# Attention on one core: value products and row sum products of a step side by side

## The chip, the cores and the metric

One core of one Trainium2 chip runs the whole program. The engines named here are TensorE (PE, its weight loads PEld), VectorE (DVE), ScalarE (ACT), GpSimd (POOL) and SyncE (SP), which issues most of the DMAs. The metric is the device time of one execution in microseconds (us); the median of several runs counts.

## The reference, cut to what matters

One transformer layer with modulation, four batches of 1024 rows, 512 wide: normed and modulated rows go through causal attention with 16 heads of 32, are added to the input, normed again and go through a mixture of 64 experts (6 for each row) and a shared expert. The change touches the attention alone:

```python
Q = (X @ Wq.T + bq).reshape(B, S, H, d_head) * scale
K = (X @ Wk.T + bk).reshape(B, S, H, d_head) * scale
V = (X @ Wv.T + bv).reshape(B, S, H, d_head)
scores = jnp.einsum('bqhd,bkhd->bhqk', Q, K)
scores = jnp.where(causal[None, None], scores, -jnp.inf)
attn = jax.nn.softmax(scores.astype(jnp.float32), axis=-1)
out = jnp.einsum('bhqk,bkhd->bqhd', attn, V).reshape(B, S, D)
```

## The kernel before, in words

A loop runs over the four batches; after it come the routed experts. Every engine has its own instruction list, written out by hand, and takes it strictly in order; semaphores (the calls of `need`) tie the lists together. Nothing is planned at run time.

Within a batch, attention goes over four groups of four heads (`NG`, `GH`). For a group the queries and keys stand in SBUF as stacks of 97 rows: high and low parts, so that one matmul gives a product of nearly full precision, and a row for the negated maximum of each query. So scores come out of the matmul with their maximum already taken off, and the maxima must be known beforehand. They come from a first pass.

First pass (`unit`, L1470; `unit_max`, L1136): 48 units a group. A unit is one matmul of a query tile (128 rows) with up to 512 keys into one of three PSUM banks; VectorE adds the causal mask and takes the maximum of each row. Unit n waits until VectorE is done with unit n-3. The units of group g+1 run between the products of group g (those of group 0 during the projections). The widths of the 48 units, in order: 12 of 512; 4 of 384; 4 of 512; 4 of 256; 4 of 512; 4 of 128; 4 of 512; 4 of 384; 4 of 256; 4 of 128. At the end the maxima are negated, turned by TensorE (`turn_max`), and go into the stack by a DMA.

Second pass, 12 steps a group (`STEPS`). A step is one chunk of 512 queries (c is 0 or 1) against one tile of 128 keys: four key tiles for the first chunk, eight for the second. In steps 1 to 3 and 9 to 11 the columns ahead of the diagonal are left out, so these steps are 384, 256 and 128 columns wide; all others are 512 wide. Steps 0 to 3 and 8 to 11 contain the diagonal, and each of their scores has a second, short matmul with the mask. For each step:

- `score` (L1487), four times, one for each head: keys times queries into one of three PSUM banks in turn. A score waits until ScalarE is done with the score three before it.
- ScalarE writes the exponential of each score into `p_buf`, which holds two steps (L847).
- `weigh` (L1503) with bank 0: four matmuls, one for each head, values times exponentials, accumulated over the steps into 32 rows each of one PSUM bank. With bank 1: the same with a matrix of ones instead of the values, which gives the row sums. In fp32 each of these is two passes, so the profile has eight matmul records for each `weigh`. The two of a step read the exponentials of the step before.

After the last step of a chunk ScalarE copies outputs and sums out of PSUM (L475), and VectorE takes 1/sum in four links and later makes the high part of the normed output (`sum_step`, `out_high`); these stand in VectorE's list at fixed places among the maxima of the units. In groups 1 to 3 the second chunk of the group before is treated there as well.

How many units a step takes is fixed by `share_units`: 5, 4, 4, 3, 5, 6, 8, 5 and 8 in steps 0 to 8 and none in steps 9 to 11. `more_units(PARTS[i])` issues units up to that share of the step's own. In the last group there are no units. In step 9 (`TURN`) the maxima of the next group are turned.

Of the kernel before, what the change touches and what calls it, by code (L numbers as in the profile page):

```python
# [78 lines left out]
PARTS = (0.2, 0.4, 0.8)  # L79
# [172 lines left out]
def build(nc, x, wqkvo, bq, bk, bv, bo, gate_w, bias, w_gu, w_dn, ws_gu, ws_dn, c_t, wmod, out):  # L252
# [10 lines left out]
    with ctx:  # L263
# [165 lines left out]
        def need(eng, name, n):  # L429

            eng.wait_ge(s[name], n)
# [983 lines left out]
        def _(pe):  # L1415
# [30 lines left out]
            def body(it):  # L1446
# [23 lines left out]
                def unit(g, u):  # L1470
                    i, kc, j, w = UNITS[u]
                    n = g * DPG + u
                    if u == 0:
                        pe.wait_ge(s_stk[g % 3], 128 * (g // 3 + 1))
                    if n >= 3:
                        need(pe, "df", n - 2)
                    elif n == 0:
                        need(pe, "key", 1)
                    pe.matmul(unit_bank[n % 3][:, 0:w], q_stk[g % 3][0:STK, j, i * P:i * P + P],  # L1479
                              k_stk[g % 3][0:STK, j, kc * CH:kc * CH + w], start=True, stop=True).then_inc(s["dq"], 1)  # L1480

                def turn_max(g):
                    n = g * DPG + NU
                    need(pe, "negm", g + 1)
                    pe.transpose(unit_bank[n % 3][0:GH * NT, 0:P], negm[:, :], ident[:, :]).then_inc(s["dq"], 1)

                def score(g, st, j):  # L1487

                    c, kt, q0 = STEPS[st]
                    if st == 0 and j == 0:  # L1490
                        pe.wait_ge(s["m"], 16 * (g + 1))
                    v = GH * (g * NS + st) + j
                    if v >= 3:
                        need(pe, "ex", v - 2)
                    last = pe.matmul(score_bank[v % 3][:, q0:CH], k_stk[g % 3][0:STK, j, kt * P:kt * P + P],  # L1495
                                     q_stk[g % 3][0:STK, j, c * CH + q0:(c + 1) * CH], start=True, stop=True,
                                     skip_group_check=True)
                    if kt * P >= c * CH:
                        last = pe.matmul(score_bank[v % 3][:, q0:q0 + P], ident_b[:, :], mask_t[:, :], start=False,  # L1499
                                         stop=True, skip_group_check=True)  # L1500
                    last.then_inc(s["st"], 1)

                def weigh(g, st, bank):  # L1503

                    c, kt, q0 = STEPS[st]
                    need(pe, "ex", GH * (g * NS + st) + GH)
                    if bank == 0 and kt == 0 and g * NC + c >= 1:
                        need(pe, "od", g * NC + c)
                    first, final = kt == 0, kt == (c + 1) * CH // P - 1
                    for j in range(GH):  # L1510
                        h = GH * g + j
                        lhs = v_rows[:, kt, h * DH:(h + 1) * DH] if bank == 0 else ones[:, :]
                        last = pe.matmul(pC[j * DH:(j + 1) * DH, bank, q0:CH], lhs, p_buf[:, st % 2, j, q0:CH],  # L1513
                                         start=first, stop=final, skip_group_check=True)
                    if bank:
                        last.then_inc(s["pv"], 1)
# [21 lines left out]
                for g in range(NG):  # L1538
                    done = [0]
                    for st in range(NS):  # L1540
                        n = SHARE[st] if g + 1 < NG else 0

                        def more_units(part, n=n, st=st, g=g, done=done):


                            upto = sum(SHARE[:st]) + (n + EARLY if g + st == 0 else round(n * part)) if n else 0
                            while done[0] < upto:
                                unit(g + 1, done[0])
                                done[0] += 1

                        if g + st == 0:
                            more_units(1)
                        score(g, st, 0)
                        more_units(PARTS[0])
                        score(g, st, 1)
                        score(g, st, 2)
                        more_units(PARTS[1])
                        if st:
                            weigh(g, st - 1, 0)
                        score(g, st, 3)  # L1560
                        more_units(PARTS[2])
                        if st == TURN and g + 1 < NG:
                            more_units(1)
                            turn_max(g + 1)
                        if st:
                            weigh(g, st - 1, 1)
                        more_units(1)
                    weigh(g, NS - 1, 0)
                    weigh(g, NS - 1, 1)
# [64 lines left out]
                end_of_batch(pe, "pe")  # L1634

            batches(pe, body)

            turn_keys(s["val_last"], s["vt_last"])
# [102 lines left out]
```

## Time and profile before

| | us |
|---|---|
| Median of 3 runs | 2136.38 (2132.69 to 2136.63) |
| Profiled execution, first to last instruction (span; the page gives no other time of it) | 2135.2 |
| TensorE busy | 1743.3 |
| VectorE busy | 1357.5 |
| ScalarE busy | 753.2 |
| GpSimd busy | 483.0 |

Busy time is summed over all stages, and these have different bounds; matmuls are pipelined, so two of them overlap in the records, and the distance from start to start tells more than the duration. The attention of the first batch runs from about 185 to 357 us; the page shows the granted clock of TensorE in 40 slices of the span, in tenths of full speed.

```profile
PE   4399998879999987999998789998806777777875
DVE  3556877755687875668787566878684444454443
ACT  2314554231455323145531314552103333343332
PEclk9699999899999998999999999999957878798777
```

The slices with eights and nines for PE hold the projections and the attention of the four batches; the last quarter of the span is the routed experts.

### The profile page before, as it was taken

The page shows a single profiled execution, that of the slowest core. Times are in us where ns is not written, and L with a number is a line of the kernel's source. Part 1 is how long each engine was busy: PE and PEld are TensorE (multiplying, and loading weights), DVE is VectorE, ACT ScalarE, POOL GpSimd, SP SyncE. Part 2 cuts the span into 40 slices and gives each one's busy share as a digit, 9 for nine tenths or more (in the row PEclk, how much of TensorE's full clock was granted, in tenths as well). Part 3 has the DMA queues.
Part 4 walks back from the last instruction along what each step waited for, and adds up shares of the span by engine and source line. Part 5 has one row for each costly group of instructions (what it writes and reads, how often), then busy time and mean ns, then how long its engine had stood idle before and what let it go on. Part 6 is the DMA issues. An engine that isn't in the chain of part 4 may idle for free. (4 is left out here: it accounts for less than half of the span.)

```text
span 2135.2 us, 28747 instructions
## 1 busy us (share of the span) xinstructions
PE 1743.3 (82%) x9301; PEld 1055.7 (49%) x9301; DVE 1357.5 (64%) x3430; ACT 753.2 (35%) x1440; POOL 483.0 (23%) x476
## 2 busy tenths in 40 slices
PE   4399998879999987999998789998806777777875
PEld 0275444667544566744456674445604444444443
DVE  3556877755687875668787566878684444454443
ACT  2314554231455323145531314552103333343332
POOL 2000102410001331000133000013303444444443
PEclk9699999899999998999999999999957878798777
DMA  8684213148322214833321573421135777787774
GB/s 353 261 220 128 61 71 110 65 169 213 105 61 108 87 49 184 213 90 81 112 78 45 195 202 81 121 75 75 59 102 144 200 194 194 199 215 209 202 188 94
DMA packets 105408, 299.57 MB, mean 140 GB/s; under 512 B 23591, under 2 KB 24243, under 8 KB 99223
## 3 DMA queue, kind: packets, MB, share of 16 engines
q1 hardware_dynamic: 94012, 271.17, 40.4%
q0 software_dynamic: 11264, 26.75, 7.0%
q8 instruction: 71, 1.16, 0.2%
q14 instruction: 61, 0.49, 0.1%
HBM read 221.85 MB, written 75.47 MB: 139 GB/s over the span
## 5 line engine op out<-in xcount | busy, mean ns | idle before, releaser
L1141 DVE CUSTOM_DVE_ANT_0 pD<-pD,mask 128x512 f32<-128x512 f32 (+3 forms) x512 | 284.5, 577 | 86.6 <-PE pD L1479 83.5
L847 ACT ACTIVATE p_buf<-pA 128x512 f32<-128x512 f32 (+3 forms) x512 | 242.4, 498 | 225.9 <-PE pA L1499 137.9
L722 POOL TENSOR_TENSOR od<-od,tmp 128x512 f32<-128x512 f32 x32 | 41.1, 1283 | 902.0 <-DVE tmp L1172 902.0
L1495 PE MATMUL pA<-q_stk,k_stk 97*128 97x512 f32 (+3 forms) x512 | 199.1, 413 | 1.6 <-ACT p_buf L847 1.6
L1479 PE MATMUL pD<-k_stk,q_stk 97*128 97x512 f32 (+3 forms) x512 | 189.3, 389 | 2.8 <-DVE mx L1141 2.3
L1433 PE MATMUL pA<-wgs,gt 128*96 128x384 f32 x768 | 173.2, 382 | 9.7 <-DVE gt L1377 9.7
L1141 DVE CUSTOM_DVE_ANT_0 pB<-pB,mask 128x512 f32<-128x512 f32 (+3 forms) x256 | 149.3, 583 | 47.9 <-PE pB L1479 46.0
L777 POOL DMA_INDIRECT out<-ye,ids x64 | 117.9, 1842 | 245.7 <-DVE ye L1370 200.8
L1513 PE MATMUL pC<-p_buf,v_rows 128*32 128x512 f32 (+3 forms) x1536 | 166.6, 506 | 2.0 <-ACT od L475 2.0
L1513 PE MATMUL pC<-p_buf,ones 128*32 128x512 f32 (+3 forms) x1536 | 164.8, 501 | 0.0
L847 ACT ACTIVATE p_buf<-pB 128x512 f32<-128x512 f32 (+3 forms) x256 | 124.2, 485 | 100.7 <-PE pB L1499 96.9
L1495 PEld LDWEIGHTS pA<-q_stk,k_stk 97*128 97x128 f32 x512 | 100.0, 198 | 114.8 <-ACT p_buf L847 96.1
L1662 PE MATMUL pC<-wed,hte 97*96 97x512 f32 x256 | 154.0, 733 | 0.6 <-ACT hte L891 0.6
L1433 PEld LDWEIGHTS pA<-wgs,gt 128*96 128x96 f32 x768 | 138.5, 188 | 23.0 <-DVE gt L1377 10.2
L1646 PE MATMUL pB<-ident,gath 96*128 96x96 f32 x256 | 42.4, 301 | 122.1 <-DMA gath<-htab,idg 122.1
L1370 DVE SCALAR_TENSOR_TENSOR ye<-pC,gath,gbs 96x512 f32<-96x512 f32 x64 | 47.8, 747 | 142.8 <-ACT gbs L885 112.2
L1479 PEld LDWEIGHTS pD<-k_stk,q_stk 97*128 97x128 f32 x512 | 97.2, 195 | 69.2 <-DVE mx L1141 47.6
L1382 DVE TENSOR_TENSOR wgs<-weg,wgs 128x1536 fp32r<-128x1536 f32 x64 | 111.7, 1745 | 13.8 <-DMA oh<-ohb 11.6
L1479 PE MATMUL pB<-k_stk,q_stk 97*128 97x512 f32 (+3 forms) x256 | 99.8, 390 | 19.6 <-DMA k_stk<-scr_row 15.3
L1141 DVE DVE_READ_ACCUMULATOR2_ANT mx<- 128x1 f32 x768 | 108.6, 141 | 0.0
L898 ACT ACTIVATE wgs<-weg 128x1536 fp32r<-128x1536 f32 x64 | 94.4, 1475 | 36.1 <-DMA weg<-in_w_gu 36.1
L1495 PE MATMUL pB<-q_stk,k_stk 97*128 97x512 f32 (+3 forms) x256 | 103.2, 403 | 0.0
(229 smaller groups left out, 3367.8 us busy)
## 6 DMA issues: line engine op xcount, KB each, us to landing
weg<-in_w_gu SPq DMA_DIRECT2D x64, 768.0 KB, 6.1
q_stk<-scr_qk SPq DMA_DIRECT2D x48, 512.0 KB
k_stk<-scr_qk SPq DMA_DIRECT2D x48, 512.0 KB
wed<-in_w_dn SPq DMA_DIRECT2D x64, 384.0 KB, 4.4
scr_qk<-hi_s SPq DMA_DIRECT2D x64, 256.0 KB, 2.1
scr_qk<-lo_s SPq DMA_DIRECT2D x64, 256.0 KB, 2.3
x_rows<-in_x SPq DMA_DIRECT2D x10, 1024.0 KB, 8.1
wq<-scr_w SPq DMA_DIRECT2D x10, 1024.0 KB, 6.4
```

What stands on the lines that cost most here:

```text
L777: pool.indirect_dma_start(out, bass.IndirectOffsetOnAxis(ap=ids[r][:, :], axis=0), ye[r % 2][:, :], None, compute_op=ALU.add).then_inc(s[" ...
L847: act.activation(p_buf[:, st % 2, j, q0:CH], score_bank[v % 3][:, q0:CH], ACT.Exp).then_inc(s["ex"], 1)
L898: act.activation(wgs[0][r % 2][:, :, :], weg[r % 4][:, :, :], ACT.Copy).then_inc(s["wgh"], 1)
L1141: dve.tensor_tensor_reduce(unit_bank[n % 3][:, 0:w], unit_bank[n % 3][:, 0:w], mask[:, x0:x0 + w], 1.0, -3e38, ALU.add, ALU.max, mx[:, j, ...
L1370: dve.scalar_tensor_tensor(out=ye[r % 2][:, :], in0=pC[0:CAP, r % 2, :], scalar=gath[r % 4][:, bass.ds(e + D, 1)], in1=gbs[r % 2][:, :], o ...
L1382: dve.tensor_tensor(wgs[1][r % 2][:, :, :], weg[r % 4][:, :, :], wgs[0][r % 2][:, :, :].bitcast(F32), ALU.subtract).then_inc(s["wgl"], 1)
L1433: last = pe.matmul(dst, lhs(a, k), rhs(b, k), start=t == 0, stop=t == len(terms) - 1)
L1479: pe.matmul(unit_bank[n % 3][:, 0:w], q_stk[g % 3][0:STK, j, i * P:i * P + P], k_stk[g % 3][0:STK, j, kc * CH:kc * CH + w], start=True, st ...
L1495: last = pe.matmul(score_bank[v % 3][:, q0:CH], k_stk[g % 3][0:STK, j, kt * P:kt * P + P], q_stk[g % 3][0:STK, j, c * CH + q0:(c + 1) * CH ...
L1513: last = pe.matmul(pC[j * DH:(j + 1) * DH, bank, q0:CH], lhs, p_buf[:, st % 2, j, q0:CH], start=first, stop=final, skip_group_check=True)
L1646: last = pe.transpose(pB[:, r % 2, k * CAP:(k + 1) * CAP], gath[r % 4][:, k * P:k * P + P], ident[0:CAP, 0:CAP])
L1662: last = pe.matmul(pC[0:CAP, r % 2, :], hte[r % 2][:, k, :], wed[r % 4][:, k, :], start=k == 0, stop=k == 1)
```

## The change

In a step the value products stood between the third and the fourth score, and the row sum products behind the fourth score and most of the step's units. Now the row sum products follow the value products at once, and both stand ahead of the fourth score. The second part of the step's units moves from behind the third score to ahead of it. No instruction is added or removed, and the lists of the other engines stay as they are.

```diff
                         score(g, st, 0)
                         more_units(PARTS[0])
                         score(g, st, 1)
+                        more_units(PARTS[1])
                         score(g, st, 2)
-                        more_units(PARTS[1])
                         if st:
                             weigh(g, st - 1, 0)
+                            weigh(g, st - 1, 1)
                         score(g, st, 3)
                         more_units(PARTS[2])
                         if st == TURN and g + 1 < NG:
                             more_units(1)
                             turn_max(g + 1)
-                        if st:
-                            weigh(g, st - 1, 1)
                         more_units(1)
                     weigh(g, NS - 1, 0)
                     weigh(g, NS - 1, 1)
```

## Rows read from the trace of the kernel before

**Rows 1.** The page's first part, busy time and share of each engine.

```profile
PE 1743.3 (82%) x9301; PEld 1055.7 (49%) x9301; DVE 1357.5 (64%) x3430; ACT 753.2 (35%) x1440; POOL 483.0 (23%) x476
```

**Rows 2.** Eight stretches, group 1: length; busy PE, PEld, DVE, ACT, POOL; clock, DMA share, GB/s.

```profile
235.63:239.98 4.35, 4.35 (x29) 1.74 (x28) 3.68 (x13) 1.32 (x5) 0.00 (x0) 1.00 1.04 223
239.98:243.28 3.30, 3.30 (x29) 1.62 (x28) 2.86 (x10) 0.98 (x4) 1.29 (x1) 1.00 1.03 207
243.28:246.51 3.23, 3.23 (x27) 1.73 (x26) 2.53 (x9) 1.49 (x5) 1.02 (x1) 1.00 0.69 155
246.51:249.43 2.92, 2.92 (x26) 1.73 (x26) 2.65 (x11) 2.51 (x5) 0.28 (x1) 1.00 0.00 0
249.43:254.04 4.61, 4.61 (x29) 2.08 (x28) 3.63 (x14) 2.76 (x6) 0.00 (x0) 1.00 0.00 0
254.04:258.67 4.63, 4.63 (x28) 2.14 (x27) 4.28 (x18) 2.18 (x5) 0.00 (x0) 1.00 0.00 2
258.67:263.30 4.63, 4.63 (x31) 1.96 (x30) 4.28 (x17) 2.44 (x5) 1.65 (x2) 1.00 0.00 0
263.30:267.41 4.11, 4.11 (x31) 1.86 (x30) 2.56 (x16) 1.76 (x5) 0.93 (x1) 1.00 0.02 4
```

**Rows 3.** Order of time on TensorE, group 1: start us, duration us, line, operands.

```profile
235.20 0.51 PE L1479 MATMUL pD<-k_stk,q_stk 97*128 97x512 f32 x1 [0.16 <-DVE mx L1141]
...
249.43 1.07 PE L1513 MATMUL pC<-p_buf,v_rows 128*32 128x512 f32 x8
250.43 0.50 PE L1495 MATMUL pB<-q_stk,k_stk 97*128 97x512 f32 x1
250.76 0.52 PE L1479 MATMUL pD<-k_stk,q_stk 97*128 97x256 f32 x2
...
252.77 0.39 PE L1495 MATMUL pA<-q_stk,k_stk 97*128 97x512 f32 x1
253.00 0.39 PE L1479 MATMUL pD<-k_stk,q_stk 97*128 97x512 f32 x1
```

**Rows 4.** Order of time on VectorE, group 1, maxima of units.

```profile
235.01 0.13 DVE L1141 DVE_READ_ACCUMULATOR2_ANT mx<- 128x1 f32 x1
...
251.08 0.43 DVE L1141 CUSTOM_DVE_ANT_0 pD<-pD,mask 128x256 f32<-128x256 f32 x1 [0.89 <-PE pD L1479]
...
251.43 0.73 DVE L1141 CUSTOM_DVE_ANT_0 pD<-pD,mask 128x512 f32<-128x512 f32 x1
...
252.08 0.73 DVE L1141 CUSTOM_DVE_ANT_0 pB<-pB,mask 128x512 f32<-128x512 f32 x1
```

**Rows 5.** Order of time on TensorE, end of group 0.

```profile
230.03 0.41 PE L1513 MATMUL pC<-p_buf,v_rows 128*32 128x128 f32 x8
230.25 0.40 PE L1513 MATMUL pC<-p_buf,ones 128*32 128x128 f32 x8
230.58 0.50 PE L1495 MATMUL pA<-q_stk,k_stk 97*128 97x512 f32 x1
```

**Rows 6.** Order of time on TensorE, group 3.

```profile
341.60 1.07 PE L1513 MATMUL pC<-p_buf,v_rows 128*32 128x512 f32 x8
342.59 0.50 PE L1495 MATMUL pA<-q_stk,k_stk 97*128 97x512 f32 x1
343.02 1.06 PE L1513 MATMUL pC<-p_buf,ones 128*32 128x512 f32 x8
...
355.33 0.33 PE L1495 MATMUL pB<-q_stk,k_stk 97*128 97x128 f32 x1
```

**Rows 7.** Order of time on ScalarE, group 3, exponentials.

```profile
343.13 0.60 ACT L847 ACTIVATE p_buf<-pA 128x512 f32<-128x512 f32 x1 [0.32 <-PE pA L1495]
...
350.33 0.49 ACT L847 ACTIVATE p_buf<-pA 128x384 f32<-128x384 f32 x1 [0.80 <-PE pA L1499]
...
353.38 0.38 ACT L847 ACTIVATE p_buf<-pA 128x256 f32<-128x256 f32 x1 [0.72 <-PE pA L1499]
...
355.76 0.28 ACT L847 ACTIVATE p_buf<-pB 128x128 f32<-128x128 f32 x1 [0.62 <-PE pB L1499]
```

## The prediction, made before the changed kernel ran

> **What bounds the kernel now.** I read the page's engine shares first [rows 1]: TensorE 82% of the span, VectorE 64%, ScalarE 35%. Shares over the span settle nothing, so next I cut the attention of one head group into stretches and asked for each engine's busy time in them [rows 2]. I call the four value products of step k V(k), the four row sum products R(k), the scores of a step s0 to s3, the first-pass units u0 to u47 of a group, and block Bk the stretch from V(k) to V(k+1). The eight rows are B0 to B7 of group 1 in the first batch. In each, TensorE is busy for the whole stretch and its granted clock is 1.00, the upper level; VectorE is busy 26.47 of the 31.78 us that they sum to, so it has 5.31 us left. TensorE's order is the bound here, but VectorE is close behind, and what matters is whether its spare time stays usable. So I went on to the order of time on TensorE [rows 3] and on VectorE [rows 4], then to the places where value and sum products already stand together [rows 5], and to the exponentials of the last group, where no units fill the gaps [rows 6, 7].
>
> Two rules of the code are needed. A unit's matmul waits until the unit three before it has been reduced by VectorE (three banks); a score waits for the exponential of the score three before it (three banks). TensorE runs in order, so what waits holds up all behind it.
>
> **What the change removes.** Where R follows V at once, V of 128 columns takes 0.22 us from start to start; from R to a score it is 0.33 [rows 5]. So leaving the weighing costs 0.11. Entering costs about 0.10: score to R is 0.43 [rows 6], score to unit, with the same 0.33 matmul after a weighing, is 0.33 [rows 3]. The first unmasked 512 product after a weighing takes 0.33 against 0.23 in a run of them [rows 3], another 0.10 where that place goes away. A 512 weighing takes 1.00 [rows 3], so I take V to R as 1.00 - 0.11 = 0.89; the widest pair in one piece that rows 5 show is 128 wide, so the other end is 1.00 (no saving). Removed per merged pair: 0.21 to 0.31. Merged pairs: steps 1 to 10 of each group, 10 x 16 groups = 160. Step 11 gives nothing: R(10), V(11) and R(11) already stand together, and afterwards V(10) and R(10) stand together and s3 cuts them from V(11).
>
> The Trainium skill, "TensorEngine Tiling (Array Packing)", Key Properties, says that changing the tiling mode drains TensorE. The 0.11 and 0.10 above agree with it; by that rule alone the sum would be a plain gain (a rival below). Its section on the PSUM bottleneck warns the other way: packing speeds up TensorE and not whoever empties PSUM. The sum by that second rule is the one that follows.
>
> **What it moves: the units.** Before, a weighing of 1.00 us stands twice in each step with units on both sides, so VectorE works through the three banks during each. Afterwards one weighing of 1.89 us has no unit in it, and all units of a block stand between s3 and the next s2. VectorE runs dry in the weighing, and then TensorE runs into the three-bank wait, since a 512 unit costs VectorE 0.65 and TensorE 0.23.
>
> Worked for B4, time 0 at V(4): R 0.89, s3 1.89, u23 2.23 (0.34 after s3). VectorE starts it 0.32 later, as 250.76 to 251.08 shows [rows 3, 4]: 2.55. u23 (256 wide) takes 0.35, each 512 unit 0.65 [rows 4]: u23 to u26 end at 2.90, 3.55, 4.20, 4.85. The block now has seven units (u23 to u29) before s2, and u29 waits for u26. The release comes 0.14 (the accumulator read) plus 0.05 later, as the read at 235.01 and the unit at 235.20 show [rows 3, 4]: 5.04. u29 takes 0.16, s2 to V 0.32: B4 = 5.52 against 4.61 now [rows 2], +0.91. Without the wait it would be 4.30.
>
> The others the same way; VectorE's 384 and 128 units are estimated as linear in width from rows 4 (0.51, 0.25).
> - B3: VectorE still has u17 until 1.44, then u18 and u19 until 2.74; u22 starts at 2.93, s2 0.22 later, V 0.32 after it: 3.47 against 2.92, +0.55 (2.51 without the wait).
> - B5: u30 starts on VectorE at 2.49; u30, u31, a 0.34 link of the 1/sum chain, u32, u33 end at 4.60; u36 at 4.79, then 0.28 + 0.32: 5.39 against 4.63, +0.76 (4.30).
> - B6: u37 from 2.61, three units of 384 end at 4.11; u42 at 4.30, then 0.60: 4.90 against 4.63, +0.27 (4.33).
> - B7: u43 from 2.67, u44 ends at 3.27; u47 at 3.46, then 0.16 and three masked scores with the step into V, 1.01: 4.63 against 4.11, +0.52 (3.84).
> - B0 to B2 have four, three and four units, few enough for the three banks: no new wait, -0.30, -0.14 and -0.27.
>
> B3 to B7 sum to +3.01 a group, of which the waits for VectorE are 4.63 and the removed switches -1.62. B0 to B2 sum to -0.71. In groups 1 and 2 the unit ahead of B0 waits for VectorE already (235.20 [rows 3]); s2 with its mask now comes behind it instead of ahead: +0.25.
>
> A cross-check: VectorE's dry times in the eight blocks come to about 8.0 us by the same working. Its 26.47 of work plus these is 34.5, against 31.78 + 3.01 - 0.71 = 34.1.
>
> **What it moves: the exponentials.** The next s2 waits for the exponential of s3, and R no longer stands between. From a 512 s3: 0.54 to ScalarE's start (342.59 to 343.13), 0.60, 0.05 = 1.19 [rows 6, 7]; the scores on the way take 0.33 + 0.23 + 0.23 = 0.79. With units between it is hidden; where there are none (the last steps of each group and all of group 3) 0.40 is waited and 0.31 saved: +0.09. For 384 and 256 (0.49 and 0.38 on ScalarE) wait and saving cancel to within 0.1. The block into step 4 of group 3 gains 0.23; the next waits for ScalarE's copy of the outputs in any case. B0 to B9 of group 3 then sum to about zero, and B8 and B9 of the others too.
> B10 loses: V(11) now follows s3 of step 11 at once and needs its exponential: 0.43 (355.33 to 355.76) + 0.28 + 0.05 + 0.10 for entering = 0.86, where 0.33 is the score's own: +0.53, in all 16 groups [rows 6, 7].
>
> Other queues: in step 9 the turned maxima move behind R, so their copy and DMA have one weighing less until the next group's first score; B9, B10 and most of B8, over 5 us by the working above, still cover them, so I cost it at nothing (uncovered, it would show as a wait of the next group's first score). No DMA changes its place on SP or POOL, and what ScalarE waits for from the weighing comes earlier.
>
> **Sum.** Twelve groups with units: 12 x (3.01 - 0.71) = 27.6; ahead of B0, 8 x 0.25 = 2.0; B10, 16 x 0.53 = 8.5; the rest about +0.3. Together +38.4 us. The span of the profiled execution is 2135.2, and the page has no longer time for it; the median of the runs is 1.2 above. 2136.4 + 38.4 = 2174.8.
>
> **Rivals.**
> - *VectorE keeps up* (the other side). Mechanism: the waits for the unit three before, in B3 to B7. If they cost nothing, a group gains 0.71 + 1.62 and loses 0.53: 12 x -1.80 + 2.0 + 2.4 = -17, 2119. It decides from the point where those waits sum to less than 1.4 us a group, where I work out 4.63. For it: VectorE has 5.31 us left in these stretches. Against: that time lies inside the weighing, where there is nothing to reduce. 0.13.
> - *The switches alone count*: all 160 merges gain 0.25 and no exponential is waited for either: -40, 2096. This is the drain rule of the Trainium skill taken alone. Against: B10's wait follows from rows 6 and 7 directly. 0.03.
> - *The two cancel*: the waits are 1.1 to 1.8 us a group, 2136 within 0.2%. 0.08.
> - *The pair saves nothing inside*: V to R stays 1.00 for all widths: +0.11 x 160 = +18 on the forecast, 2192. For it: no wide pair is seen in one piece. Against: rows 5. 0.08.
> The order of TensorE's queue is the program's, so the change does what it says.
>
> **How the numbers follow.** My forecast has 0.68, with a range of its own of 2155 to 2190 (wake-up and start times wrong by 0.1 us in each of 5 x 12 blocks and 16 ends is about 8 us; B3 and B7 rest on backlogs carried over from the block before, another 10). The range of the whole: 2128 to 2195, which leaves out the two gaining rivals (0.16) and little at the top. About 0.2% (4.3 us) is what a measurement can tell from no change. Slower: 0.68 + 0.08, and a little of the cancelling case, 0.77; same 0.08; faster 0.15.
>
> **What would show it.** Right: sixteen records of V and R in one piece, about 1.9 us at 512; gaps on TensorE ahead of units ended by VectorE's maxima, largest ahead of the last units of a block; VectorE idle over 1 us once in each block; B4 near 5.5 and B10 near 1.9 us; an idle time of 0.4 us ahead of V(11) ended by the exponential. Wrong: units that start without a gap after s3, a VectorE with no longer idle times than now, or a lower granted clock in the blocks, for which I have no price.

## The result, and the profile after

The changed kernel takes 2167.97 us in the median of 4 runs (2165.22 to 2170.09), the kernel before 2136.51. The ratio is 1.0145, with a 95% interval of 1.0124 to 1.0166: slower by 31 us, where 38 were forecast (2174.8). The span of the profiled execution went from 2135.2 to 2163.5 us.

The page's first part of the changed kernel, to set beside [rows 1]: the same instructions, less busy time on TensorE and VectorE, and a longer span. So the time did not go into work but into waiting between instructions.

```profile
span 2163.5 us, 28747 instructions
PE 1733.4 (80%) x9301; PEld 1067.7 (49%) x9301; DVE 1347.9 (62%) x3430; ACT 757.2 (35%) x1440; POOL 487.3 (23%) x476
```

The blocks B0 to B10 of group 1 after the change (length; busy time of TensorE, weight loads, VectorE, ScalarE, GpSimd; clock, DMA share, GB/s). The first eight answer to [rows 2].

```profile
238.78:242.91 4.13, 4.13 (x30) 1.93 (x29) 3.04 (x11) 1.75 (x4) 0.00 (x0) 1.00 1.04 223
242.91:245.86 2.95, 2.95 (x28) 1.71 (x27) 2.57 (x8) 1.13 (x4) 1.28 (x1) 1.00 1.05 211
245.86:248.87 3.01, 3.01 (x26) 1.74 (x25) 2.38 (x11) 1.60 (x5) 0.35 (x1) 1.00 0.71 155
248.87:252.22 3.35, 3.24 (x27) 1.76 (x26) 3.35 (x13) 2.95 (x6) 0.94 (x1) 1.00 0.03 10
252.22:257.75 5.53, 5.22 (x28) 2.10 (x27) 3.57 (x15) 2.47 (x5) 0.00 (x0) 1.00 0.00 0
257.75:263.08 5.33, 5.05 (x29) 2.10 (x28) 4.09 (x19) 2.35 (x5) 0.02 (x1) 1.00 0.01 2
263.08:267.96 4.88, 4.69 (x30) 2.28 (x29) 4.03 (x16) 2.29 (x5) 1.58 (x2) 1.00 0.00 0
267.96:272.56 4.60, 4.19 (x31) 2.04 (x30) 2.65 (x17) 1.81 (x5) 0.98 (x1) 1.00 0.00 0
272.56:275.90 3.34, 3.31 (x27) 1.46 (x26) 0.82 (x2) 1.69 (x5) 0.00 (x0) 1.00 0.02 5
275.90:278.59 2.69, 2.59 (x26) 1.34 (x25) 2.55 (x7) 1.21 (x5) 0.00 (x0) 1.00 0.03 6
278.59:280.36 1.77, 1.40 (x20) 0.68 (x19) 1.70 (x4) 0.56 (x2) 0.00 (x0) 1.00 0.00 0
```

B0 to B2 became shorter (4.35, 3.30, 3.23 before), B3 to B7 longer (2.92, 4.61, 4.63, 4.63, 4.11 before); the clock stayed at its upper level, 1.00, in all. The same lengths recur within 0.03 us in the other groups with units and in all four batches, but for B0 of a batch's first group. In B0 to B7 VectorE's busy time leaves 8.10 of 33.78 us, where it left 5.31 of 31.78 [rows 2]. In the profiled executions the attention of the four batches, from the first to the last value product of each, takes 699.2 us for 667.6 before: 31.6 more, the whole of the loss. What lies outside is 3 us shorter there.

One long block shows how. TensorE in B4 of the changed kernel, every record (the last line is the first half of V(5)):

```profile
252.22 1.06 PE L1513 MATMUL pC<-p_buf,v_rows 128*32 128x512 f32 x8
253.10 1.04 PE L1513 MATMUL pC<-p_buf,ones 128*32 128x512 f32 x8
254.07 0.50 PE L1495 MATMUL pB<-q_stk,k_stk 97*128 97x512 f32 x1
254.41 0.51 PE L1479 MATMUL pD<-k_stk,q_stk 97*128 97x256 f32 x2
254.76 0.40 PE L1479 MATMUL pB<-k_stk,q_stk 97*128 97x512 f32 x1
255.27 0.50 PE L1479 MATMUL pD<-k_stk,q_stk 97*128 97x512 f32 x1
255.61 0.39 PE L1495 MATMUL pA<-q_stk,k_stk 97*128 97x512 f32 x1
255.92 0.49 PE L1479 MATMUL pD<-k_stk,q_stk 97*128 97x512 f32 x1
256.57 0.33 PE L1479 MATMUL pB<-k_stk,q_stk 97*128 97x128 f32 x1 [0.15 <-DVE mx L1141]
256.73 0.45 PE L1495 MATMUL pA<-q_stk,k_stk 97*128 97x512 f32 x1
257.21 0.33 PE L1479 MATMUL pD<-k_stk,q_stk 97*128 97x128 f32 x1
257.38 0.45 PE L1495 MATMUL pB<-q_stk,k_stk 97*128 97x512 f32 x1
257.75 0.64 PE L1513 MATMUL pC<-p_buf,v_rows 128*32 128x512 f32 x4
```

V to R is 0.88 and R to the score 0.97, so the joined weighing takes 1.85 us for 2.00 in two. Then the units (L1479) come: the first three (u23 to u25, two of them in the row at 254.41) start within 0.35 us, and from the fourth on each starts 0.51 to 0.65 us after the one ahead of it, where a 512 product in a run takes 0.23. VectorE beside it, the maxima of the units:

```profile
252.24 0.47 DVE L1141 CUSTOM_DVE_ANT_0 pB<-pB,mask 128x256 f32<-128x256 f32 x1
252.62 0.14 DVE L1141 DVE_READ_ACCUMULATOR2_ANT mx<- 128x1 f32 x1
254.72 0.43 DVE L1141 CUSTOM_DVE_ANT_0 pD<-pD,mask 128x256 f32<-128x256 f32 x1 [1.96 <-PE pD L1479]
255.07 0.14 DVE L1141 DVE_READ_ACCUMULATOR2_ANT mx<- 128x1 f32 x1
...
257.02 0.14 DVE L1141 DVE_READ_ACCUMULATOR2_ANT mx<- 128x1 f32 x1
```

It is done with the last unit of the block before 0.5 us into the weighing and idle for 1.96 us; before, its longest idle time in this stretch was 0.89 [rows 4]. Then it is busy to the end, and TensorE follows it: the unit at 255.27 (u26) starts 0.06 after the read at 255.07 ends (0.14 long), the unit at 257.21 (u29) 0.05 after the one at 257.02 ends.

### The profile page after: what moved, and what is told of

The parts are those of the page before. It is cut to its first block and busy times, and to the rows that moved or that the text cites. A ratio compares the mean times of both kernels' runs of the same rounds, so it can differ in the third digit from the quotient of the medians.

```text
span 2163.5 us, 28747 instructions
## 1 busy us (share of the span) xinstructions
PE 1733.4 (80%) x9301; PEld 1067.7 (49%) x9301; DVE 1347.9 (62%) x3430; ACT 757.2 (35%) x1440; POOL 487.3 (23%) x476
## 5 line engine op out<-in xcount | busy, mean ns | idle before, releaser
L1479 PE MATMUL pD<-k_stk,q_stk 97*128 97x512 f32 (+3 forms) x512 | 191.3, 396 | 15.4 <-DVE mx L1141 9.7
L1433 PE MATMUL pA<-wgs,gt 128*96 128x384 f32 x768 | 167.7, 373 | 9.8 <-DVE gt L1377 9.7
L1479 PEld LDWEIGHTS pD<-k_stk,q_stk 97*128 97x128 f32 x512 | 96.9, 195 | 66.7 <-DVE mx L1141 57.6
L1479 PE MATMUL pB<-k_stk,q_stk 97*128 97x512 f32 (+3 forms) x256 | 101.3, 396 | 25.9 <-DMA k_stk<-scr_row 16.1
```

The costliest lines, as they stand in the source:

```text
L1433: last = pe.matmul(dst, lhs(a, k), rhs(b, k), start=t == 0, stop=t == len(terms) - 1)
```

## The experiments

Theory A is the prediction's: VectorE runs dry in the joined weighing, then TensorE waits at the three unit banks; a smaller part of the loss is the wait of V(11) for an exponential. Rival X puts the loss down to the exponentials (the next s2 waits for the one of s3), rival Y to the joined weighing itself. Block lengths of group 1 in all kernels, as distances of the value products' starts in the traces (us; "lead" is the distance from V(11) of the group before to V(0); the two kernels with six score banks in group 3 keep in group 1, within 0.05, the lengths of the kernels they are built on):

| kernel | lead | B0 | B1 | B2 | B3 | B4 | B5 | B6 | B7 | B8 | B9 | B10 |
|---|---|---|---|---|---|---|---|---|---|---|---|---|
| before | 5.60 | 4.35 | 3.30 | 3.23 | 2.92 | 4.61 | 4.63 | 4.63 | 4.11 | 3.42 | 2.66 | 1.36 |
| changed | 5.86 | 4.13 | 2.95 | 3.01 | 3.35 | 5.53 | 5.33 | 4.88 | 4.60 | 3.34 | 2.69 | 1.77 |
| row sums moved alone | 5.62 | 4.01 | 2.96 | 2.90 | 3.17 | 5.26 | 5.12 | 4.92 | 4.60 | 3.34 | 2.69 | 1.77 |
| units moved alone | 5.86 | 4.29 | 3.29 | 3.23 | 3.15 | 4.89 | 4.83 | 4.56 | 4.11 | 3.43 | 2.66 | 1.35 |
| changed, cheap maxima | 5.33 | 3.96 | 2.96 | 2.88 | 2.83 | 4.62 | 4.86 | 4.48 | 4.46 | 3.34 | 2.69 | 1.77 |
| before, cheap maxima | 5.08 | 4.35 | 3.29 | 3.23 | 2.93 | 4.54 | 4.65 | 4.59 | 4.11 | 3.43 | 2.66 | 1.35 |
| changed, last step as before | 5.84 | 4.13 | 2.96 | 3.02 | 3.35 | 5.55 | 5.31 | 4.89 | 4.60 | 3.34 | 2.69 | 1.35 |
| joined in steps 1 to 3 alone | 5.61 | 4.01 | 2.96 | 2.90 | 3.17 | 4.62 | 4.65 | 4.60 | 4.12 | 3.42 | 2.66 | 1.35 |

**The row sum products moved alone.** Against the changed kernel:

```diff
                         score(g, st, 1)
-                        more_units(PARTS[1])
                         score(g, st, 2)
+                        more_units(PARTS[1])
                         if st:
                             weigh(g, st - 1, 0)
                             weigh(g, st - 1, 1)
```

> The row sum products are moved as in the change; the second part of the step's units stays behind the third score, directly ahead of the value products. Theory A (VectorE runs dry while the undivided weighing has no unit in it, then TensorE waits at the three unit banks): most of the loss stays, but the last waiting unit no longer holds up the third score behind it, about 0.23 us less in each of four blocks (B3 to B6) and 0.25 less ahead of B0 in groups 1 and 2: 12 x 0.92 + 8 x 0.25 = 13 us less than the changed kernel, about 2155. Rival X (the third score's wait for the exponential of the fourth score of the step before makes the loss): that distance gets one unit shorter, so at least the changed kernel's 2168. Rival Y (value and row sum products in one piece are slow in themselves): 2168 as well.

Measured: 2157.54 us, ratio to before 1.0087 (1.0059 to 1.0116). The attention takes 689.4 us, 9.8 less than in the changed kernel. As theory A had it, B3 to B5 and the lead fall by 0.18 to 0.27; B6, expected to fall too, stays (4.92 for 4.88), and B0 and B2, which were not named, fall by 0.12 and 0.11. Rivals X and Y expected no fall.

**The units moved alone.** Against the kernel before:

```diff
                         score(g, st, 1)
+                        more_units(PARTS[1])
                         score(g, st, 2)
-                        more_units(PARTS[1])
                         if st:
                             weigh(g, st - 1, 0)
```

> The second part of the units is moved ahead of the third score as in the change; the row sum products stay where they were. Theory A: the two weighings of a step still feed VectorE between them, so only the place ahead of B0 in groups 1 and 2 loses, 8 x 0.25 = 2 us: 2137 to 2140. If the units' place were the cause, it would be near 2168.

Measured: 2146.55 us, ratio 1.0024 (0.9994 to 1.0053), not told from no change by the time; the trace is plainer: the attention takes 676.1 us, 8.5 more than before, where 2 were expected. The lead's 0.25 came as expected. Not expected: B3, B4 and B5 are longer by 0.23, 0.28 and 0.20. There the last unit ahead of a weighing needs a bank that VectorE has only just left, also with the weighings apart, and s2 now stands behind it: in B4 of group 1 that unit starts 0.06 after the read that frees its bank. So this part is no bystander: 8.5 us alone, the row sums alone 21.8, both 31.6.

**Cheaper maxima, in both orders.**

```diff
                     x0 = kc * CH - i * P + S - P
+                    d = 2 if w > P else 1
-                    dve.tensor_tensor_reduce(unit_bank[n % 3][:, 0:w], unit_bank[n % 3][:, 0:w], mask[:, x0:x0 + w], 1.0, -3e38, ALU.add,
+                    dve.tensor_tensor_reduce(unit_bank[n % 3][:, 0:w:d], unit_bank[n % 3][:, 0:w:d], mask[:, x0:x0 + w:d], 1.0, -3e38, ALU.add,
...
-                    dve.tensor_scalar(negm[:, :].rearrange("p (j i) -> p j i", j=GH), mx[:, :, :, 0], -1.0, None,
-                                      ALU.mult).then_inc(s["negm"], 1)
+                    dve.tensor_scalar(negm[:, :].rearrange("p (j i) -> p j i", j=GH), mx[:, :, :, 0], -1.0, -60.0,
+                                      ALU.mult, ALU.add).then_inc(s["negm"], 1)
```

> The changed order with cheaper maxima: VectorE takes them over every second column of pieces wider than 128 columns, and 60 is added to what is taken off the scores (softmax does not depend on it), so a 512 unit costs VectorE about what a 256 unit costs now, 0.38 us for 0.65. Every other instruction stays. Theory A: the waits at the unit banks nearly go, and what is left is the gain of the joined weighings: per group with units -0.79 (B0 to B2) -1.6 (B3 to B7) +0.41 (B10), so about 22 us less than the order of before with the same maxima, near 2110. Rivals X and Y: the loss has nothing to do with VectorE, so this kernel stays some 30 us above the order of before with the same maxima.

> The order of before with the same cheaper maxima as in the kernel ahead. All theories: TensorE hardly waits for the maxima in this order, only ahead of B0 in groups 1 and 2 (about 0.5 us each), so 2130 to 2136.

Measured: changed order 2128.26 us, ratio 0.9946 (0.9928 to 0.9964); order of before 2126.07 us, ratio 0.9938 (0.9907 to 0.9969). The second lies below the 2130 to 2136 that were expected: the lead falls by the expected 0.52 and the attention by 5.4 us, and the rest of the 14 us between the medians lies outside the attention and stays unexplained. With VectorE's work cut, the two orders cannot be told apart: the attention takes 661.4 us in the changed one and 662.2 in the one of before, where the full maxima put 31.6 between them. That is theory A against X and Y, since nothing but the maxima was touched (the 60 added to them costs no instruction). But the gain of 22 us that it expected did not show. B3 to B7 sum to 21.25 us for the 19.28 that the prediction's working gave without any wait, so by that working, which is an estimate, 1.97 of the 4.41 us of waiting (23.69 less 19.28) stay. A reason for them is in B4 of this kernel, TensorE first, VectorE second:

```profile
249.75 0.52 PE L1480 MATMUL pD<-k_stk,q_stk 97*128 97x256 f32 x2
250.11 0.40 PE L1480 MATMUL pB<-k_stk,q_stk 97*128 97x512 f32 x1
250.48 0.50 PE L1480 MATMUL pD<-k_stk,q_stk 97*128 97x512 f32 x1
```

```profile
250.07 0.30 DVE L1142 CUSTOM_DVE_ANT_0 pD<-pD,mask 128x128 f32<-128x128 f32 x1 [2.28 <-PE pD L1480]
250.29 0.14 DVE L1142 DVE_READ_ACCUMULATOR2_ANT mx<- 128x1 f32 x1
```

Even with 128 elements to reduce, it is 0.73 us from the start of u23 (249.75) to that of u26 (250.48), which takes its bank: 0.32 until VectorE starts, 0.36 until its read ends, 0.05 to the start. So u26 starts 0.37 after u25 (250.11), and not 0.23: after a dry weighing the fourth unit waits for that way round, even where VectorE has little to reduce. In B7 the fourth unit starts 0.06 after the read of the first in the same way. In B5 the links of the 1/sum chain, which were not made cheaper, stand between the maxima as well. That more than three banks would bring the expected gain is argued and not shown: all eight banks are taken, and no run here has more for the units. Halves of a bank are no way out by the Trainium skill, "PSUM — Partial Sum Buffer", section on bank collisions: two engines on one bank and the same partitions collide even at different addresses; no run here shows it.

**Step 11 in the order of before.** Against the changed kernel:

```diff
                         if st:
                             weigh(g, st - 1, 0)
-                            weigh(g, st - 1, 1)
+                            if st < NS - 1:
+                                weigh(g, st - 1, 1)
                         score(g, st, 3)
...
+                        if st == NS - 1:
+                            weigh(g, st - 1, 1)
                         more_units(1)
```

> The changed kernel, but step 11 of each group in the order of before (row sum products of step 10 behind the fourth score). Theory A's second part (V(11) waits for the exponential of the score right ahead of it): B10 falls from 1.77 to 1.36 us, all other blocks stay; 16 x 0.41 = 6.6 us less than the changed kernel, about 2161. If the exponential is not what V(11) waits for, B10 stays at 1.77.

Measured: 2163.95 us, ratio 1.0126 (1.0100 to 1.0152). The interval overlaps that of the changed kernel, so the time alone does not decide; the block does: B10 is 1.35 to 1.36 in all 16 groups for 1.77, and no other block moved by more than 0.02, B0 of the batches' first groups apart. In the changed kernel the wait stands in the trace by name (TensorE at the end of group 1, and ScalarE's exponential):

```profile
279.05 0.61 PE L1513 MATMUL pC<-p_buf,ones 128*32 128x256 f32 x8
279.59 0.33 PE L1495 MATMUL pB<-q_stk,k_stk 97*128 97x128 f32 x1
279.76 0.23 PE L1499 MATMUL pB<-mask_t,ident_b 128*128 128x128 bf16 x1
280.36 0.42 PE L1513 MATMUL pC<-p_buf,v_rows 128*32 128x128 f32 x8 [0.37 <-ACT p_buf L847]
```

```profile
280.03 0.28 ACT L847 ACTIVATE p_buf<-pB 128x128 f32<-128x128 f32 x1 [1.05 <-PE pB L1499]
```

From s3 (279.59) to V(11) (280.36) are 0.77 us, and the block is 0.41 longer than before: 16 x 0.41 = 6.6 us of the loss.

**Six score banks in group 3, changed order.**

```diff
+        def bank_of(v):
+            return score_bank[v % 3] if v < V0 else (unit_bank + score_bank)[(v - V0) % 6]
...
-                    if v >= 3:
+                    if v == V0:
+                        need(pe, "df", DPG * NG)
+                    elif V0 + 3 <= v < V0 + 6:
+                        need(pe, "ex", V0)
+                    elif v >= V0 + 6:
+                        need(pe, "ex", v - 5)
+                    elif v >= 3:
                         need(pe, "ex", v - 2)
```

`V0` is the first score of group 3; scores and exponentials take `bank_of(v)`.

> The changed kernel with six score banks in group 3 and nothing else. Rival X (the wait for the exponential of the fourth score makes the loss): the loss of group 3 goes and shows how large this part is. Theory A: blocks of group 3 fall by the 0.2 to 0.4 us of their waits, about 2.6 us a batch with the first step, 10 us in all, so 2157; B10 stays at 1.77; groups 0 to 2 do not change at all, so at least 20 us of the loss remain.

Measured: 2159.32 us, ratio 1.0105 (1.0080 to 1.0130). Group 3 falls from 32.8 to 30.1 us between V(0) and V(11) and by 0.45 ahead of them, 3.2 us a batch or 12.7 in all (2.6 and 10 expected); all of it is waiting for exponentials, and the part ahead of V(0) is in the kernel before too, whose lead there is 4.17 for 4.19 in the changed kernel. Groups 0 to 2 stay. So rival X is right for group 3 and B10 and wrong for the rest: against before, group 3 lost 0.57 a batch, 2.3 us, of which 0.42 is its B10. One block of 512 in group 3 with six banks:

```profile
343.45 1.07 PE L1523 MATMUL pC<-p_buf,v_rows 128*32 128x512 f32 x8
344.33 1.04 PE L1523 MATMUL pC<-p_buf,ones 128*32 128x512 f32 x8
345.31 0.73 PE L1505 MATMUL pA<-q_stk,k_stk 97*128 97x512 f32 x2
345.87 0.63 PE L1505 MATMUL pB<-q_stk,k_stk 97*128 97x512 f32 x2
346.49 1.06 PE L1523 MATMUL pC<-p_buf,v_rows 128*32 128x512 f32 x8
```

Four scores and a joined weighing take 3.04 us, for 3.31 with the weighings apart and 3.47 joined, both with three banks. No run has the weighings apart with six banks, so the 0.27 is not shown to be the joining alone. Rival Y falls by other numbers: 0.88 and 0.97 in the joined weighing, the cheaper maxima, and the next kernel, where joining with three banks makes blocks shorter.

**Joined where it pays.** Against the kernel before:

```diff
+                        pair = 1 <= st <= 3 and g + 1 < NG
                         if st:
                             weigh(g, st - 1, 0)
+                        if pair:
+                            weigh(g, st - 1, 1)
                         score(g, st, 3)
...
-                        if st:
+                        if st and not pair:
                             weigh(g, st - 1, 1)
```

> The order of before; only in steps 1 to 3 of the groups with units do the row sum products follow the value products (the units stay behind the third score). These steps have three or four units between two weighings, few enough for the three banks. Theory A: the joined weighing gains there and nothing waits: B0, B1, B2 of groups 0 to 2 shorter by 0.34 each, as the kernel with the row sum products moved alone showed them, 12 x 1.0 = 12 us less than before, about 2125. Rivals X and Y: no gain, 2136 or more.

Measured: 2120.69 us, ratio 0.9932 (0.9909 to 0.9955). The attention takes 658.9 us, 8.7 less than before; the rest of the 17 us between the medians lies outside it and stays unexplained. B0 to B2 fall by 0.33 to 0.34 each, as theory A had it; B3 of groups 1 and 2 rises by 0.25, which was not expected. There VectorE comes out of the joined blocks with one unit more still to reduce: it has no break in B3, for 0.27 us before, and the unit 2.21 us into the block starts 0.06 after the read that frees its bank. In group 0, where no chunk of a group before stands in VectorE's list, B3 stays (2.91). TensorE in B0 of this kernel: the units stand two and two and start without a gap.

```profile
235.46 1.06 PE L1513 MATMUL pC<-p_buf,v_rows 128*32 128x512 f32 x8
236.34 1.04 PE L1513 MATMUL pC<-p_buf,ones 128*32 128x512 f32 x8
237.31 0.44 PE L1495 MATMUL pA<-q_stk,k_stk 97*128 97x384 f32 x1
237.59 0.23 PE L1499 MATMUL pA<-mask_t,ident_b 128*128 128x128 bf16 x1
237.63 0.48 PE L1479 MATMUL pB<-k_stk,q_stk 97*128 97x512 f32 x1
237.96 0.39 PE L1479 MATMUL pD<-k_stk,q_stk 97*128 97x512 f32 x1
```

**The same, and group 3 joined with six score banks.** The kernel just named with `pair = 1 <= st <= (3 if g + 1 < NG else NS - 2)` and the six banks of above.

> The kernel just named, and in group 3 (no units there) steps 1 to 10 joined as well, with the scores of that group going round six banks, the three of the units added, so that a score waits for the exponential of the score six before. Theory A: the wait for the fourth score's exponential goes and the joined weighing keeps its gain, about 0.24 us in nine blocks (the block behind step 4 waits for the copy of the outputs in any case) and 0.4 at the group's first step: 2.6 x 4 = 10 us, so 2114. If the waits of group 3 had another cause, its blocks would stay near those of the changed kernel and the time near 2127.

Measured: 2115.84 us, ratio 0.9911 (0.9889 to 0.9932), the fastest version here: 22 us below the kernel before by the medians of these runs (2137.89) and about 52 below the changed one. Its interval overlaps that of the kernel just named; in the trace group 3 takes 29.7 us for 32.3 there, and 3.73 for 4.17 ahead of it, 12 us in all.

## Why the prediction was right, point by point

- **What bounds.** Right: TensorE's order, with VectorE close behind. The clock did not move (1.00 in every block).
- **Price of joining.** V to R at 512 wide was taken as 0.89 and is 0.88; R to the score was 1.00 and is 0.97. In B0 to B2 the sum came out close by luck: -0.30, -0.14 and -0.27 were worked out, -0.22, -0.35 and -0.22 measured. Joining is worth 0.33 to 0.34 in each of the three, as the kernels with the units behind s2 show, and the working gave B1 less than half of that. Against it, "no new wait" was wrong for B0 and B2 of the changed order, where the last unit stands ahead of s2 and waits for its bank; it costs 0.11 to 0.12 in each. In B0, VectorE's read and the unit that follows it by 0.06:

```profile
242.09 0.14 DVE L1141 DVE_READ_ACCUMULATOR2_ANT mx<- 128x1 f32 x1
```

```profile
242.29 0.50 PE L1479 MATMUL pB<-k_stk,q_stk 97*128 97x512 f32 x1
```

- **Waits at the unit banks.** The mechanism as described in B4 to B7: one long idle time of VectorE, then TensorE at VectorE's pace. B3 to B7: +0.55, +0.91, +0.76, +0.27, +0.52 forecast, +0.43, +0.92, +0.70, +0.25, +0.49 measured; 3.01 against 2.79 a group. VectorE's dry times in the eight blocks come to 8.10 us, 8.0 by the cross-check. Two of the signs did not come as written. VectorE is idle for over 1 us in B0, B4, B5 and B7 (1.09, 1.96, 1.24, 1.86), but for 0.85 at most in B6, 0.38 and 0.63 in B1 and B2, and not at all in B3, where it works off what B2 left, as the working of B3 has it. And the longest idle time of TensorE that B4 prints, 0.15, stands ahead of the unit at 256.57 and not ahead of the last. The Trainium skill, "Perfetto Trace Analysis", Optimization Strategy, reads the same gap coming back on the engine that should be saturated as a possible lack of PSUM. The kernel with cheaper maxima agrees: with less to reduce, waiting at the three banks stayed, 0.73 us for one way round.
- **Lead of groups 1 and 2.** +0.25 forecast, +0.25 measured.
- **Exponentials.** B10 +0.53 forecast, +0.41 measured, in 16 groups 2 us less: entering the weighing after the wait was charged 0.10 on top of the 0.05 of waking, and the exponential started 0.44 and V 0.05 after its end. B8 and B9 were to cancel: -0.08 and +0.03. Group 3 was worked out as +0.53 a batch and lost 0.57: B10 0.42, and 0.15 in B0 to B9, which were to sum to about zero. The copy and DMA of the turned maxima were costed at nothing, and the leads show nothing: +0.25 as forecast ahead of groups 1 and 2, +0.02 ahead of group 3.
- **Small numbers.** From rows 4, linear in width gives 0.50 and 0.20 for 384 and 128, where 0.51 and 0.25 are written, and the pieces named add up to 4.63 and 4.14 where 4.60 and 4.11 stand for B5 and B6. In a run of maxima the traces have 0.52 and 0.25, so no more than 0.03 us a block hangs on the sums.
- **The sum.** 38.4 forecast, 31.5 by the medians. The terms that were off are B0 to B2 (gain 0.71 worked out, 0.79 measured, 12 x 0.08 = 1.0 us), B3 to B7 (12 x 0.22 = 2.6 us too large) and B10 (1.9 us too large); B0 of the first group of a batch, which waits for other things too, and what lies outside the attention make up the rest, and vary between runs by as much.
- **The rivals.** That VectorE keeps up (2119) fell: the waits are 4.41 us a group, far above the 1.4 from which it was to decide, and above the 1.1 to 1.8 at which the two cancel. The cheaper maxima, with 1.97 us of waiting left, show that it would not have come out at its price either. That the switches alone count fell with the sign of the change and with B10. That the joined weighing saves nothing inside fell with 0.88.
- **Not seen ahead.** The moving of the units was priced at the lead alone. Moved by itself it costs three blocks as well; in the joined order that cost was part of each block's working and did not stand out as that edit's.

## What to carry to other kernels

An engine that is idle for 17% of a stretch (VectorE, 5.31 of 31.78 us in B0 to B7 before) can still be the next bound: what counts is how long its buffer lasts against the longest time in which nobody feeds it. Joining two pieces of work that do not feed it doubles that time, so work out, for each block, how many producers come in a row afterwards against how many buffers there are. With the row sum products moved alone, blocks of three or four units gained 0.33 to 0.34 us and blocks of five to seven lost 0.25 to 0.65. The best version joins in the first kind and, with six score banks, in group 3, where there are no units. Even there the block behind the joined ones pays: B3 lost 0.25 in groups 1 and 2 to what VectorE had left over.

## What was not expected of the hardware

The profile names far less waiting than there was. From 190 to 1494 us, the four batches of the changed kernel, it puts down to VectorE's maxima, as idle time of TensorE ahead of units, these two rows (us in total, times, longest):

```profile
PE pD L1479 <- DVE mx L1141: 9.7, 31, 0.5
...
PE pB L1479 <- DVE mx L1141: 6.4, 16, 0.9
```

That is 16 us, and for 5.5 of it the kernel before has the like (2.3 and 3.2). The busy times of the rows above say no more: in B3 to B7 of group 1 TensorE is idle for 1.30 us. By the distances from start to start, less the working without waits, these blocks contain 4.41 us of waiting, an estimate, and 12 x 4.41 = 53 us in the groups with units. A matmul's record lasts 0.39 to 0.50 us though the next one could start after 0.23, so the first part of every wait is covered by the record ahead and does not count as idle. The Trainium skill, "Perfetto Trace Analysis", Tensor Engine Instruction, says that the end of a matmul is estimated and not observed; no run here shows how far off it is, but the records overlap, as that of 255.27 runs to 255.77 with the next from 255.61. On TensorE, waits are read from starts.
